# x turned by VectorE in 32 x 32 blocks instead of by TensorE, from batch 2 on, and another order of O's parts in the last batch

**Profile.** One profiled execution on the slowest core, in us unless ns is written; L12 is line 12 of the kernel. 1 busy time (PEld: TensorE's weight loads), 2 busy tenths in 40 slices (PEclk: granted clock), 3 DMA queues, 4 the chain that ended last, 5 costly groups with the idle time before them and its releaser, 6 DMA issues.

```text
span 1724.4 us, 68515 instructions
## 1 busy us (share of the span) xinstructions
PE 1692.8 (98%) x28787; PEld 1254.6 (73%) x28787; DVE 1126.5 (65%) x4057; ACT 982.1 (57%) x3592; POOL 389.0 (23%) x480
## 2 busy tenths in 40 slices
PE   9999999999999999999999999999999999999996
PEld 7788888888888887666666666666666666666664
DVE  5767776766777777466666666666666666666665
ACT  5777777777777777244444444444444444444444
POOL 4533333333333333011111111111111111111111
PEclk9999999999999999999999999999999999999999
DMA  6032222221221216444343343443433434434331
GB/s 233 21 116 57 57 54 51 50 50 50 50 51 50 50 38 132 106 76 86 73 84 78 76 86 75 79 81 71 86 78 79 85 72 84 78 77 84 71 68 24
DMA packets 213404, 127.79 MB, mean 74 GB/s; under 512 B 79372, under 2 KB 194776, under 8 KB 213096
## 3 DMA queue, kind: packets, MB, share of 16 engines
q1 hardware_dynamic: 211712, 122.80, 33.1%
q10 hardware_dynamic: 1384, 0.60, 0.1%
HBM read 72.82 MB, written 50.33 MB: 71 GB/s over the span
## 4 chain that ended last, share of the span: by engine, by line
PE 94%; DVE 2%; ACT 1%; DMA 1%; issue 1%; POOL 0%; SPq 0%; POOLq 0%; DVEq 0%; ACTq 0%
PE ps L746 38%; PE ps L717 19%; PE ps L487 14%; PE ps L564 7%; PE ps L600 5%; PE ps L545 4%; PE ps L579 4%; PE ps L526 2%; PE ps L587 1%; PE ps L474 1%; DMA wstage<-in_L_cond_W_qkv_dram 1%; ACT P L1129 0%; DMA GI<-gscr 0%; DVE nmx L814 0%; PE ps L508 0%
## 5 line engine op out<-in xcount | busy, mean ns | idle before, releaser
L746 PE MATMUL ps<-whh,hT 128*32 128x192 f32 x16384 | 713.2, 326 | 13.0 <-DVE hT L1035 11.8
L746 PEld LDWEIGHTS ps<-whh,hT 128*32 128x32 f32 x16384 | 496.3, 110 | 211.4 <-DVE hT L1035 81.4
L1254 ACT ACTIVATE v<-ps 128x128 f32<-128x128 f32 x512 | 139.3, 272 | 431.7 <-PE ps L746 431.7
L717 PE MATMUL ps<-wih,x1T 128*32 128x256 f32 x6144 | 376.6, 379 | 0.7 <-ACT x1T L1148 0.7
L1373 POOL TENSOR_TENSOR outG<-hG,GI 128x128 f32<-128x128 f32 x256 | 117.6, 459 | 911.3 <-DVE hG L1028 911.3
L1009 DVE SCALAR_TENSOR_TENSOR v<-v,ps 128x64 f32<-128x64 f32 x512 | 113.2, 221 | 275.1 <-ACT v L1254 275.1
L717 PEld LDWEIGHTS ps<-wih,x1T 128*32 128x32 f32 x6144 | 199.5, 110 | 106.7 <-ACT x1T L1148 0.9
L1129 ACT ACTIVATE P<-ps,nmx 128x256 f32<-128x256 f32 x496 | 229.5, 483 | 0.0
L1262 ACT ACTIVATE v<-v 128x64 f32<-128x64 f32 x512 | 131.1, 256 | 105.5 <-DVE v L1014 105.3
L1312 POOL TENSOR_TENSOR rq<-msq,mh 128x16 f32<-128x16 f32 x64 | 185.9, 2905 | 5.4 <-POOL msq L1308 0.2
L814 DVE TENSOR_REDUCE nmx<-ps 128x4 f32<-128x1024 f32 x128 | 156.2, 1220 | 27.5 <-PE ps L545 27.5
(11 more groups left out here) (111 smaller groups left out, 1972.8 us busy)
## 6 DMA issues: line engine op xcount, KB each, us to landing
gscr<-nat SPq DMA_DIRECT2D x96, 256.0 KB, 3.0
GI<-gscr SPq DMA_DIRECT2D x124, 192.0 KB, 4.9
xb<-in_x_dram SPq DMA_DIRECT2D x16, 512.0 KB, 3.6
xres<-in_x_dram SPq DMA_DIRECT2D x32, 256.0 KB, 3.0
xscr<-x1s SPq DMA_DIRECT2D x32, 256.0 KB, 2.0
xblk<-x1s SPq DMA_DIRECT2D x128, 64.0 KB, 2.6
GI<-xscr SPq DMA_DIRECT2D x128, 64.0 KB, 2.6
out_dram<-outG SPq DMA_DIRECT2D x128, 64.0 KB, 2.3
```

What stands on the lines that cost most here:

```text
L717: last = pe.matmul(F[G % 2][q, n], x1T[:, tt % 2, j, c, :], wih[:, c, g * D + 256 * half:g * D + 256 * half + 256], start=(c == 0), stop=( ...
L746: last = pe.matmul(ps[32 * j:32 * j + 32, q, 0:192], hT[:, 32 * c:32 * c + 32], whg[:, c, :, 128 * j + 64 * q:128 * j + 64 * q + 64], star ...
L1254: s.activation(v_rz[:, q, :], ps[:, q, 64:192], ACT.Tanh, scale=0.5).then_inc(s_tr, 1)
```

**Timings so far.**

- median of 3 runs: 1725.5 us (1723.92 to 1725.7)
- profiled execution's own time: 1726.43 us
- span of the profiled execution: 1724.4 us
- mean granted clock of TensorE: 0.998
- TensorE busy (matmuls): 1692.8 us, 98%
- VectorE busy: 1126.5 us, 65%
- ScalarE busy: 982.1 us, 57%
- GpSimd busy: 389.0 us, 23%
- attention: about the first 690 us of the span

**Computes.**

```python
def rms_norm(x, g):
    return x * rsqrt(mean(x * x, axis=-1) + 1e-6) * g

def attention(x, emb):                       # x [16, 256, 512]
    scale, shift = split(emb @ W_emb + b_emb, 2)
    xn = rms_norm(x, g_norm) * (1.0 + scale) + shift
    q, k, v = heads(xn @ W_qkv)              # 16 heads of 32
    q, k = rms_norm(q, g_q), rms_norm(k, g_k)
    o = softmax(q @ k.T * 32 ** -0.5) @ v
    return o + merge(o) @ W_out

x = x + attention(x, cond[:, None, :])
x = x + gru(initial_state=cond, inputs=x)    # 256 steps, one after the other
```

**Patch.** x of the batches 2 to 15 goes another way. It is loaded by 16 DMAs in pieces of 32 values (128 bytes), so that on partition 32a + t lie the columns 32a to 32a + 31 of each group of 128, of the rows t, 32 + t, and so on. ScalarE squares all 1,024 values of a partition in one instruction, VectorE sums them by groups of 128, and TensorE multiplies with Gs, a matrix that adds up the four partition groups and gives the sum to each of them: the piece "sums", at step 1 in the first slot. GpSimd takes the power and multiplies x by it. VectorE turns all 32 x 32 blocks in one instruction (w = 2), and applies scale and shift from SBUF. TensorE's 8 turns of x, and ScalarE's two squares with accumulation, are gone for these batches. Gs is made once by GpSimd ahead of the first batch. In the last batch VectorE makes O's high and low parts at other places of its sequence.

```diff
--- before.py
+++ after.py
@@ -39,12 +39,12 @@
 
         return [((("project", b, 1, 2), None, None, None)[v], None, None),
                 ((None, ("out", b - 1, 1), ("out", b, 0), None)[v], None, None)]
-    rows = ("rows", m, v - 2) if m < NB and v > 1 else None
+    sums = ("sums", m) if m < NB else None
     return [
         [(("project", n, 0, 1), None, None), (("project", n, 1, 1), None if b else ("turn", 0, 1, 0), None)],
-        [(("project", n, 0, 0), ("turn", n, 0, 1), None), (("out", b - 1, 1) if b else None, ("turn", n, 1, 1), None)],
-        [(("project", n, 1, 0), ("turn", n, 0, 0), None), (("project", n, 0, 2), None, rows)],
-        [(("project", n, 1, 2) if m < NB else None, None, rows), (("out", b, 0), ("turn", n, 1, 0), None)],
+        [(("project", n, 0, 0), ("turn", n, 0, 1), sums), (("out", b - 1, 1) if b else None, ("turn", n, 1, 1), None)],
+        [(("project", n, 1, 0), ("turn", n, 0, 0), None), (("project", n, 0, 2), None, None)],
+        [(("project", n, 1, 2) if m < NB else None, None, None), (("out", b, 0), ("turn", n, 1, 0), None)],
     ][v]
 
 
@@ -114,6 +114,9 @@
         rq = sb("rq", [128, 2, NH])
         rq0 = sb("rq0", [128, NH])
         mh = sb("mh", [128, NH])
+        Gt = sb("Gt", [128, 32])
+        Gs = sb("Gs", [128, 128])
+        ssp, msp, rxp = (sb(n, [128, 8]) for n in ("ssp", "msp", "rxp"))
         nmx = sb("nmx", [128, 2, 4, 2])
         rsum = sb("rsum", [128, 2, 2, 4])
         rinv = sb("rinv", [128, 8])
@@ -126,6 +129,9 @@
         wql = sb("wql", [128, KC, 3 * D], F32R)
         a_wi = base[0]
         P = sb("P", [128, 4, 4, T])
+        sqx = sb("sqx", [128, 8, 128])
+        xt = sb("xt", [128, 2 * D])
+        assert base[0] <= a_wi + 4 * KC * 3 * D
         base[0] = a_wi + 4 * KC * 3 * D
         wih = sb("wih", [128, KC, 3 * D])
         a_qk = base[0]
@@ -135,6 +141,8 @@
         xl = [sb(f"xl{e}", [128, KC, T], F32R) for e in range(2)]
         a_xb = base[0]
         xb = sb("xb", [128, 2, D])
+
+        xq = xb.rearrange("p i d -> p (i d)")
         raw = sb("raw", [128, 2, D])
         a_wo = base[0]
         wo_h = sb("wo_h", [128, KC, D], F32R)
@@ -230,6 +238,9 @@
             sem(n) for n in ("scores", "maxima", "exps", "recips", "recips_wide", "p_turned", "p_low", "p_high", "recips_turned",
                              "pv", "o", "o_high", "o_low", "out_proj"))
         s_ev = {k: sem(f"bank{k}_empty") for k in (6, 7)}
+
+        s_gs, s_xsq, s_ssp, s_sums, s_xs2, s_xt, s_xa = (
+            sem(n) for n in ("ones_by_32", "x_block_squares", "x_block_sums", "x_sums", "x_block_scaled", "x_blocks_turned", "x_block_affine"))
         s_qk0 = [sem("q_kept0"), sem("k_kept0")]
         s_xh0, s_r11, s_raw0, s_mx0 = (sem(n) for n in ("first_x_high", "second_rows", "q_raw0", "maxima_unscaled"))
         s_xo = [sem("x1_out0"), sem("x1_out1")]
@@ -272,9 +283,20 @@
             x_j = xscr.rearrange("(t s) b (j f) -> t j b s f", s=ST, j=4)
 
             def load_x(b):
-                if b:
-                    sp.wait_ge(s_xT, 2 * b)
-                sp.dma_start(xb, x[b].rearrange("(i p) d -> p i d", p=128)).then_inc(s_x, 16)
+                if b < 2:
+                    if b:
+                        sp.wait_ge(s_xT, 2 * b)
+                    sp.dma_start(xb, x[b].rearrange("(i p) d -> p i d", p=128)).then_inc(s_x, 16)
+                    return
+                if b == 2:
+                    sp.wait_ge(s_xT, 4)
+                else:
+                    sp.wait_ge(s_xt, b - 2)
+                for a in range(4):
+                    for c in range(KC):
+                        f = 128 * c + 32 * a
+                        sp.dma_start(xq[32 * a:32 * a + 32, :].rearrange("p (r c k) -> p r c k", r=8, c=KC)[:, :, c, :],
+                                     x[b, :, f:f + 32].rearrange("(r t) k -> t r k", r=8)).then_inc(s_x, 16)
 
             def load_residual(b, i):
                 if b:
@@ -646,6 +668,13 @@
             bank_free(("project", 0, 1, 0))
             first_product(1, 0, BANK["project", 0, 1, 0], 0, 1, 2)
 
+            def sums(m, bank):
+
+                if m == 2:
+                    pe.wait_ge(s_gs, 4)
+                pe.wait_ge(s_ssp, m - 1)
+                pe.matmul(ps[:, bank, 0:8], Gs, ssp, start=True, stop=True).then_inc(s_sums, 1)
+
             def passed(piece, between=None):
                 kind, *a = piece
                 bank_free(piece)
@@ -655,6 +684,8 @@
                     turn(*a, BANK[piece])
                 elif kind == "rows":
                     x_transpose(*a, BANK[piece])
+                elif kind == "sums":
+                    sums(*a, BANK[piece])
                 else:
                     out_proj(*a, between and (lambda: passed(between)))
 
@@ -758,21 +789,39 @@
                 for i in range(2):
                     v.tensor_scalar(xb[:, i, :], xb[:, i, :], rx[:, i:i + 1], None, ALU.mult).then_inc(s_xs, 1)
 
-            def affine(b, half, bank):
+            def first_affine(half, bank):
                 r = ps[:, bank, :].rearrange("p (c t) -> p c t", c=2)
-                xo = xf1 if b < 2 and half else xf
-                v.wait_ge(s_xT, 2 * b + half + 1)
-                if b:
-                    v.wait_ge(s_xlo, 2 * b + half - 1)
+                v.wait_ge(s_xT, half + 1)
                 for k in range(2):
                     c = 2 * half + k
-                    if b == 0 and c == 0:
+                    if c == 0:
                         v.wait_ge(s_aff, 3)
-                    done = v.tensor_scalar(xo[:, k, :], r[:, k, :], Aff[:, c, b:b + 1], Shf[:, c, b:b + 1], ALU.mult, ALU.add)
-                    if b == 0:
-                        done.then_inc(s_xn, 1)
-                if b:
-                    done.then_inc(s_ev[bank], 1)
+                    v.tensor_scalar((xf, xf1)[half][:, k, :], r[:, k, :], Aff[:, c, 0:1], Shf[:, c, 0:1], ALU.mult,
+                                    ALU.add).then_inc(s_xn, 1)
+
+            def x_sums(m):
+                v.wait_ge(s_xsq, m - 1)
+                v.tensor_reduce(ssp, sqx, AXX, ALU.add).then_inc(s_ssp, 1)
+
+            def x_mean(m):
+                v.wait_ge(s_sums, m - 1)
+                if m > 2:
+                    v.wait_ge(s_rx, m + 2)
+                v.tensor_scalar(msp, ps[:, BANK["sums", m], 0:8], 1.0 / D, EPS, ALU.mult, ALU.add).then_inc(s_ev[BANK["sums", m]], 1)
+
+            def turn_x(m):
+                v.wait_ge(s_xs2, m - 1)
+                v.transpose(xt, xq).then_inc(s_xt, 1)
+
+            def affine(b, half):
+                r = xt.rearrange("p (r c t) -> p c r t", r=8, c=KC)
+                v.wait_ge(s_xt, b - 1)
+                v.wait_ge(s_xlo, 2 * b + half - 1)
+                for k in range(2):
+                    c = 2 * half + k
+                    done = v.tensor_scalar(xf[:, k, :].rearrange("p (r t) -> p r t", r=8), r[:, c], Aff[:, c, b:b + 1], Shf[:, c, b:b + 1],
+                                           ALU.mult, ALU.add)
+                done.then_inc(s_xa, 1)
 
             def squares(b, i, g):
                 k = nth(b, i, g)
@@ -895,8 +944,8 @@
             v.wait_ge(s_aff, 1)
             v.scalar_tensor_tensor(out=Aff, in0=Aff, scalar=1.0, in1=vT[:, 8:12].unsqueeze(2).to_broadcast([128, KC, NB]),
                                    op0=ALU.add, op1=ALU.mult).then_inc(s_aff, 1)
-            affine(0, 0, 0)
-            affine(0, 1, 1)
+            first_affine(0, 0)
+            first_affine(1, 1)
             x_low(1)
             wq_low(1, 2)
             wq_low(1, 3)
@@ -954,27 +1003,38 @@
                         normalize(n, 0, 0)
                     elif w == 3:
                         normalize(n, 1, 0)
+                if n == NB and w < 3:
+
+                    high(p - 1)
+                    low(p - 1)
                 if p + 1 < NP:
                     maxima(p + 1, 1)
                 if w == 1 and n < NB:
                     normalize(n, 1, 1)
-                if p:
+                if p and n < NB:
                     high(p - 1)
                     low(p - 1)
-                if w == 2 and m < NB:
-                    x_scale(m)
+                if w == 1 and m < NB:
+                    x_mean(m)
                 keep_turned_p(2 * p + 1)
+                if p == NP - 1:
+                    high(p - 1)
+                    low(p - 1)
                 if p == 0:
                     normalize(0, 1, 0)
                 if n < NB:
                     if w == 0:
                         squares(n, 0, 1)
+                        if m < NB:
+                            x_sums(m)
                     elif w == 1:
                         squares(n, 0, 0)
                     elif w == 2:
                         squares(n, 1, 0)
+                        if m < NB:
+                            turn_x(m)
                 if w == 3 and m < NB:
-                    affine(m, 1, BANK["rows", m, 1])
+                    affine(m, 1)
```

(45 more changed lines are left out.)

**Effect.** The kernel needs nearly the same time, 0.33% less.

| | before | after |
|---|---|---|
| median | 1725.53 us (6 runs, 1723.92 to 1726.94) | 1719.65 us (6 runs, 1718.29 to 1720.3) |
| ratio | | 0.9967, 95% interval 0.9956 to 0.9978 |
| profiled execution's own time, its span | 1726.43 us, 1724.4 us | 1718.29 us, 1716.5 us |
| TensorE busy | 1692.8 us | 1686.7 us |
| VectorE busy | 1126.5 us | 1144.8 us |

The kernel is 5.9 us faster, 0.33% with an interval of 0.22% to 0.44%. The forecast was 9.0 us.

A forecast was written before the change was run, and what follows sets the result against it. The prediction took TensorE, busy for all 440 us of the attention, as the bound. From 1725.5 us it took 9.2 (turns less added product) and 0.6 (O's parts), added 0.8 (first load): 1716.5 us, range 1709 to 1729 us.

The forecast's parts named there:

- That TensorE alone sets the time there: Attention: TensorE busy for all of 440 us, so only its losses or gains count while other engines keep ahead.
- VectorE would do about as much as before: Attention: VectorE, busy 311 of 440 us before, was to do about the same work after the change.
- The turns of x are worth 0.86 us for each batch: TensorE, batches from 2 on: removing two groups of four turns gives 0.86 us per batch, 12.0 us for 14.
- The added product costs 0.2 us for each batch: TensorE: one product with Gs per batch, one weight load and eight columns, costs 0.2 us, 2.8 us in all.
- GpSimd ends its added work just before VectorE asks: GpSimd: some 4 us of power and product ahead of the first rows' rsqrt of q, ending just before VectorE needs it.
- the first load of x lands late: First block load comes close to its first reader, which may cost about 0.8 us once.
- The new order of O's parts gives 0.6 us: Last batch: O's parts behind VectorE's copy of PT remove most of TensorE's 0.83 us wait, taken as 0.6 us.
- The way to a slower kernel: Sixteen loads land after ScalarE reaches the squares; 14 batches stall about 2 us each, ending at 1744 us; slower's chance 0.17.
- my bound of 8.6 us: Loads of x: sixteen smaller loads take at most 8.6 us to issue, from four stores issued in 2.14 us.

**Why the direction was right and the gain a third smaller.**

The main cause of the measured gain is that TensorE, busy without a gap through the attention, was relieved of eight turns for each of 14 batches. Putting eight such turns back into the changed kernel, and nothing else, made it 10.6 us slower by the medians, and each batch 0.78 us longer, 10.9 us in all. What the change added on TensorE gave nearly half of it back: the small product that sums the squares over the partition groups cost 0.36 us for each batch. Leaving it out took 4.8 us off. More than half of this was a wait, not work.

Point by point:

- That TensorE alone sets the time there. Right. VectorE does 16 us more and GpSimd 27 us more in 440 us, and no regular batch waits for either. The one wait of the regular batches is for ScalarE, at the added product. Replacing the 16 small loads of x by one large load left every step of a regular batch as it was. That VectorE would do about as much as before was a little off: it went from 311 to 327 us of 440 us.
- The turns of x are worth 0.86 us for each batch, 12.0 us in all. Right in size: with eight such turns put back the two steps that held them grew by 0.82 us, and the whole batch by 0.78 us, 10.9 us in all.
- The added product costs 0.2 us for each batch, 2.8 us in all. This is the step that failed. It cost 0.36 us, 5.0 us in all. I priced the work with one weight load, and there are two; even so the price was nearly right, 0.16 us. What I left out is the wait: the product stands three projection products behind the turn of k, in the same PSUM bank, and ScalarE's copy has not emptied it by then. The product's first weight load waited 0.41 us, 14 times. Put ahead of the turn of the reciprocals, where the bank is free, it cost 0.16 us, step 1 went from 11.07 to 10.87 us, and the kernel from 1719.65 to 1717.04 us. The trace of before had it to be read: in one batch ScalarE's copy began at 310.90 us and took 0.59 us, to 311.49 us, while TensorE went on to the next work at 311.40 us. The Trainium skill, page "PSUM — Partial Sum Buffer", section "PSUM bank collisions raise a hardware error", says that no two engines may touch one bank in the same partitions at a time, whatever their columns; so eight columns wait for all 512. By that rule the product can escape the wait only at another place or in another bank. Here the kernel's own semaphore held it until the copy's end in all 14 batches, which fits the rule; what an earlier start would do no run shows.
- A further 0.05 us for each batch, 0.7 us in all, has no cause that I know, and the forecast had no term for it: with the turns put back a batch took 42.17 us against 41.76 us before, and the product with its wait is only 0.36 us of that. Step 1 was 0.04 us longer than before also without the product. It hardly is work for x, for batch 14 has none in either kernel, and its first three steps were 0.03, 0.04 and 0.02 us longer too.
- GpSimd ends its added work just before VectorE asks. Right for 13 batches, wrong for the first. There GpSimd has 5.6 us of work on W_out ahead of it, VectorE then waited 1.7 us for the rsqrt of q, and TensorE 1.2 us. The first batch lost 0.84 us against a regular one. I had booked 0.8 us for this batch, for another reason, that the first load of x lands late, so that the size fits is luck. The load was not the reason: with x loaded by one DMA the two steps of this batch that had grown took the same 24.10 us. That the order on GpSimd is the cause is read from the chain of waits and was not tried by an edit.
- The new order of O's parts gives 0.6 us, by taking away the wait for the copy of PT. It gave about 1.1 us in the traces, but elsewhere, so this step failed in its mechanism. I took the parts to go behind the copy. In the step with the wait of 0.83 us they stood ahead of the copy before and after, and VectorE had sat idle for 1.23 us ahead of it, until TensorE had turned P, so they could not have held it up; in the last step, where they did go behind it, the wait for the copy went from 0.88 to 0.87 us. Both waits for PT in the last batch stayed (1.7 us together in either kernel); the wait for O's low part fell from 1.7 to 0.5 us, about the 1.22 us of the reduction that it no longer stands behind. With the old order put back this wait was 1.7 us again and the stretch up to the GRU 35.1 us as before, against 34.05 us, while the median rose by only 0.6 us, which the timed runs can't tell from nothing.
- The way to a slower kernel, that 16 small loads come too late. It did not happen, though sixteen issues took 7.7 to 9.1 us, in eight of 14 batches longer than my bound of 8.6 us. A load landed 1.9 us after its issue in the median, the slowest after 8.1 us, and ScalarE never waited for one ahead of its squares.

The sum as it was forecast: -12.0 + 2.8 - 0.6 + 0.8 = -9.0 us. As measured: -10.9 us for the turns, +5.0 us for the product and its wait, +0.7 us without a known cause, +0.8 us in the first batch, -1.1 us in the last and +0.1 us in the steps of the last two batches, which is -5.4 us. The traces show -5.3 us from the first scores to the GRU's first product, and the medians -5.9 us. The turns, the product and the order of O's parts were each tried by an edit; the term of the first batch and those without a cause are read from the traces alone.

**What to carry to other kernels.**

A small piece put into the stream of an engine that sets the time costs its own length and also the wait for its buffer. Before pricing it, find who used that buffer last, add up when the reader of it ends, and put the piece where this has long happened; here the place was worth more than the work, 0.20 against 0.16 us. On TensorE look for such waits in the rows of the weight loads and in the distance between starts, since the matmul rows look busy throughout. And if a wait is removed by moving its producer earlier, check what the producer itself waits for: with the turn of k three products earlier its own input came too late, and the kernel stayed at 1719.77 us.

**What the runs showed of the hardware.**

An fp32 product of 128 x 8 with a 128 x 128 weight was two matmuls with two weight loads of 0.19 us each, while a turn of 128 x 128 of fp32 is one of each with a load of 0.14 us; in the stream the whole product took 0.16 us, and a turn 0.11 us. VectorE's turn of 128 x 1024 in blocks took 1.24 us, and GpSimd's power 1.64 us for 8 columns, 2.90 us for 16.

While GpSimd was at the low part of W_out, three of VectorE's instructions took 2.5 to 4.8 times as long, before as after. In this timeline of after, VectorE from 56 to 62 us, the product for k takes 1.69 instead of 0.68 us, the high part of O 1.35 instead of 0.28 us, and its low part 1.37 instead of 0.42 us. A copy out of PSUM at 62.13 us and a sum over squares at 62.73 us fell beside the end of the same work (57.66 to 63.26 us) and kept their 0.68 and 0.67 us.

```profile
56.03 0.68 DVE L838 TENSOR_TENSOR raw<-raw,rq 128x512 f32<-128x512 f32 x1
...
57.76 1.69 DVE L838 TENSOR_TENSOR raw<-raw,rq 128x512 f32<-128x512 f32 x1
59.38 1.35 DVE L892 CAST oh<-rTs 128x256 fp32r<-128x256 f32 x1
60.76 1.37 DVE L899 TENSOR_TENSOR ol<-rTs,oh 128x256 fp32r<-128x256 f32 x1
```

The Trainium skill, page "GPSIMD Engine Reference", section "8. Key points", says that GpSimd shares its SBUF interfaces with VectorE, and that they contend when VectorE runs in a two-port mode or with two SBUF inputs. The second row and the last agree with it, with two SBUF inputs each; the cast has one, and no row shows in which mode it ran. The first row does not: it has two SBUF inputs as well, fell into a power over 16 columns on GpSimd (54.76 to 57.66 us), and kept its 0.68 us. So with this power there was no such contention. No run here took GpSimd's work away to show the cause.
